# A vision-transformer layer on eight cores: packed V buffers, a fourth h and xn set, one pass in the last maximum, another order of the steps

### Which function is being tuned?

```python
h = concat(class_token, patches(x) @ W + b) + pos_embed
z = layernorm(h)
q, k, v = heads(z @ attn_w_qkv)                  # 12 heads of 16
a = relu(1 + qk + qk**2 / 2)                     # qk scaled; divided by its row sum
h = h + (a @ v) @ attn_w_proj + b_proj
z = layernorm(h)                                 # input of the second block
n = norm(z) * g1 + b1                            # g1, b1 by half
o = (softmax(q2 k2 / 4) @ v2) @ w_proj + b_proj  # small half: three masked variants, weighted and summed
z2 = z + o
m = gelu((norm(z2) * g2 + b2) @ w_fc1 + b_fc1) @ w_fc2 + b_fc2   # small half: three masked variants
out = h + z2 + m
```

### What was edited?

Each head takes 17 columns of the V buffers instead of 32 (a product still reads 32 columns, the last 15 of them those of the next head, or of the buffer's end, into rows that nothing reads). There are four h sets and four xn sets instead of three. The maximum steps of the last pair compute their products once. The list of steps is another one.

```diff
-H_SLOTS, Y_SLOTS = 3, PAIRS
-WORK_SETS, XT_SETS, IMG_SLOTS = 3, 2, 2
+H_SLOTS, Y_SLOTS = 4, PAIRS
+WORK_SETS, XT_SETS, IMG_SLOTS = 4, 2, 2
...
 def again(step):
 
     p, x, what, n = step
-    return 2 if (p, what) == (3, "max") else 0
+    return 0
...
 MERGE = """
-Q2 S R S A3 Q A3 S Q A E R2 S E R A S A2 E Q S E3 A4 E A E3 A E3 A R A I A2 B A2 E B A2 R B2 A2 B2 A2 E B3 Q E A3 E
-A E A2 E2 F A2 E2 A F E A3 I Q A F I A I A3 I E A F S I E2 F2 I F E2 A I2 F2 A5 Q A6 I A2 E2 I A E2 I2 S E2 A3 E3 A
-C A2 R C A C A C I A E A I C2 A2 E I E2 C3 E A3 E A E S E A E I A E I R I A J I2 A I A J2 A I2 E2 J E I A I J E3 A M
-E3 M E2 J I M E2 A M E M I J2 M J I2 E I2 E M I2 A E G E I E A M3 I4 E G E G2 E3 M3 G R G E2 G I3 M2 G M G I3 M I E
-M E M E M A N2 M N E I A M I2 M I A I2 M A I S N I M I N2 M A I A M2 A2 N3 E A I M2 I M2 D I M2 A2 I A5 M I E A M I
-M E2 D M2 E2 I2 D I2 D M2 K M K I E K I M2 E M2 I2 E K M I K2 D I E I2 M6 K E M E M3 K M2 E K M E2 I2 M I2 E2 I2 E2
-M2 I2 M2 O M2 O2 M D M I O M2 O I O M I2 M E2 O3 H E2 M2 E5 M2 E I M I H M H D H M3 I4 M2 I3 M3 L M L2 H2 L M6 L P H
-P3 L P2 L P
+Q2 S R A2 S A Q R S A Q A2 S R E2 A E R A3 E Q E2 A2 S A2 E2 I A2 E2 I E A2 E A E A R B A2 B2 A2 Q B A2 B A B A S E2
+B3 E Q E A2 E A2 E2 F A2 F E2 A4 I E A E I3 A3 F2 M I A S A I A F2 A E R A2 E I E I E M F A3 Q A F2 A2 E A3 S I E A3
+E2 I A I E2 M E A E A2 I3 E A E R C A E A E R C2 E A2 E M C A M2 A C A2 C E3 M2 C2 I E C I E2 A I A2 I A M2 J I2 E J
+E2 J I M A I E J E I E J E J I E S I E M E I J E J E A J M E A2 I4 M2 E3 M R A E I2 A G2 E2 G E I A I A E G I E2 G2
+E2 I G M2 G M2 I N G I2 N E2 I N A M I3 M2 E2 A M I2 N M E2 M N M I N M2 I N A I N A N I M I M A M A I A M I2 M2 I A
+S I A4 M2 A M2 A D I2 A4 I A2 M E3 M A M I M E D I2 M I E K M3 I K E I K I E D2 M E2 M K I M2 D I M K I M I K M K M
+I M E M2 K M E M E K E M E2 I M I3 E I E2 I E M3 I2 M I O M2 O2 M2 O M2 O I3 M2 D E H O E3 O3 E2 M E M3 E I M I2 H M
+H M D M I M2 I M2 M2 I H I M3 H2 M L4 M H M5 L P4 L P L P2
 """
...
-        vt = {x: sb(f"vt_{x}", [T, 4, HEADS, 32]) for x in "ab"}
+        vt = {x: sb(f"vt_{x}", [T, 4, HEADS * (HD + 1) + 32 - HD - 1]) for x in "ab"}
...
-                                          vt[home(p, x)][0:keys, 2 * i + u, 4 * g + qd, :],
+                                          vt[home(p, x)][0:keys, 2 * i + u, (4 * g + qd) * (HD + 1):(4 * g + qd) * (HD + 1) + 32],
...
-                nc.scalar.activation(vt[home(p, x)][:, 2 * n:2 * n + 2, :, 0:HD],
+                v_cols = vt[home(p, x)][:, 2 * n:2 * n + 2, 0:HEADS * (HD + 1)].rearrange("p u (h d) -> p u h d", h=HEADS)
+                nc.scalar.activation(v_cols[:, :, :, 0:HD],
...
-                    nc.gpsimd.memset(vt[x][:, :, :, :], 1.0).then_inc(constants_made, 1)
+                    nc.gpsimd.memset(vt[x][:, :, :], 1.0).then_inc(constants_made, 1)
```

More of the change, by code:

```diff
@@ L320 @@
 MERGE = """
-Q2 S R S A3 Q A3 S Q A E R2 S E R A S A2 E Q S E3 A4 E A E3 A E3 A R A I A2 B A2 E B A2 R B2 A2 B2 A2 E B3 Q E A3 E
-A E A2 E2 F A2 E2 A F E A3 I Q A F I A I A3 I E A F S I E2 F2 I F E2 A I2 F2 A5 Q A6 I A2 E2 I A E2 I2 S E2 A3 E3 A
-C A2 R C A C A C I A E A I C2 A2 E I E2 C3 E A3 E A E S E A E I A E I R I A J I2 A I A J2 A I2 E2 J E I A I J E3 A M
-E3 M E2 J I M E2 A M E M I J2 M J I2 E I2 E M I2 A E G E I E A M3 I4 E G E G2 E3 M3 G R G E2 G I3 M2 G M G I3 M I E
-M E M E M A N2 M N E I A M I2 M I A2 I M A I S N I M I N2 M A I A M2 A2 N3 E A I M2 I M2 D I M2 A2 I A5 M I E A M I
-M E2 D M2 E2 I2 D I2 D M2 K M K I E K I M2 E M2 I2 E K M I K2 D I E I2 M6 K E M E M3 K M2 E K M E2 I2 M I2 E2 I2 E2
-M2 I2 M2 O M2 O2 M D M I O M2 O I O M I2 M E2 O3 H E2 M2 E5 M2 E I M I H M H D H M3 I4 M2 I3 M3 L M L2 H2 L M6 L P H
-P3 L P2 L P
+Q2 S R A2 S A Q R S A Q A2 S R E2 A E R A3 E Q E2 A2 S A2 E2 I A2 E2 I E A2 E A E A R B A2 B2 A2 Q B A2 B A B A S E2
+B3 E Q E A2 E A2 E2 F A2 F E2 A4 I E A E I3 A3 F2 M I A S A I A F2 A E R A2 E I E I E M F A3 Q A F2 A2 E A3 S I E A3
+E2 I A I E2 M E A E A2 I3 E A E R C A E A E R C2 E A2 E M C A M2 A C A2 C E3 M2 C2 I E C I E2 A I A2 I A M2 J I2 E J
+E2 J I M A I E J E I E J E J I E S I E M E I J E J E A J M E A2 I4 M2 E3 M R A E I2 A G2 E2 G E I A I A E G I E2 G2
+E2 I G M2 G M2 I N G I2 N E2 I N A M I3 M2 E2 A M I2 N M E2 M N M I N M I2 N A I N A N I M I M A M A I A M I2 M2 I A
+S I A4 M2 A M2 A D I2 A4 I A2 M E3 M A M I M E D I2 M I E K M3 I K E I K I E D2 M E2 M K I M2 D I M K I M I K M K M
+I M E M2 K M E M E K E M E2 I M I3 E I E2 I E M3 I2 M I O M2 O2 M2 O M2 O I3 M2 D E H O E3 O3 E2 M E M3 E I M I2 H M
+H M D M I2 M I2 M2 I H I M3 H2 M L4 M H M5 L P4 L P L P2
 """
```

### What did one profiled run look like?

The page is one execution under the profiler, slowest core; times in us unless marked ns, Lnnn a source line. Parts: engine busy times, 40 slices in busy tenths (PEclk is TensorE's granted clock), DMA queues, the critical chain, the costliest instruction groups (busy, mean ns, idle before and its releaser), DMA issues.

```text
span 309.7 us, 7245 instructions; the slowest of 8 cores (304.4 to 309.7 us)
## 1 busy us (share of the span) xinstructions
PE 281.9 (91%) x2826; PEld 215.1 (69%) x2826; DVE 207.9 (67%) x503; ACT 170.1 (55%) x274; POOL 70.4 (23%) x54
## 2 busy tenths in 40 slices
PE   7898799979699999997999999998799989899995
PEld 6787677866477787785786776583578866658663
DVE  5169684566796478997469569897739764785502
ACT  1011486636216968242687887365784599656430
POOL 9012300181100620601247000005820004105000
PEclk9999999999969999996599999999979999999999
DMA  6866687023826807100005880000073000010212
GB/s 152 249 164 201 149 215 191 1 81 90 248 82 186 255 7 192 46 2 2 22 2 129 205 217 4 2 2 3 1 177 84 2 22 22 0 28 2 56 31 59
DMA packets 12678, 27.72 MB, mean 90 GB/s; under 512 B 3271, under 2 KB 7014, under 8 KB 12646
## 3 DMA queue, kind: packets, MB, share of 16 engines
q1 hardware_dynamic: 12646, 27.27, 33.4%
HBM read 10.63 MB, written 1.21 MB: 38 GB/s over the span
## 4 chain that ended last, share of the span: by engine, by line
PE 42%; issue 22%; DVE 14%; ACT 8%; POOL 7%; DMA 4%; SPq 2%; ACTq 0%; POOLq 0%
PE psum L647 31%; PE psum L827 6%; ACT probs L955 3%; POOL img L1013 3%; DMA img<-in_x 3%; PE psum L865 3%; DVE xn L1091 2%; DVE neg_max L1142 2%; POOL rstd_b L999 2%; PE psum L805 2%; DVE xT L1102 1%; ACT x_mlp L923 1%; DVE xn L1159 1%; DMA k_st_b<-qk_hi_b 1%; PE psum L893 1%
## 5 line engine op out<-in xcount | busy, mean ns | idle before, releaser
L955 ACT ACTIVATE probs<-psum 99x792 f32<-99x792 f32 x96 | 75.5, 832 | 33.9 <-PE psum L647 33.6
L999 POOL TENSOR_TENSOR rstd_b<-ve_b,neg_half 99x8 f32<-99x8 f32 (+1 forms) x8 | 10.9, 1356 | 164.0 <-DVE ve_b L1083 164.0
L1142 DVE TENSOR_REDUCE neg_max<-psum 99x4 f32<-99x788 f32 x48 | 44.2, 972 | 4.3 <-PE psum L647 4.1
L982 ACT ACTIVATE hid<-psum,bias_fc 128x396 f32<-128x396 f32 x48 | 27.0, 590 | 18.5 <-PE psum L827 18.3
L647 PE MATMUL psum<-w_tok,img 128*99 128x192 f32 x192 | 34.2, 330 | 2.9 <-DMA img<-in_x 2.8
L647 PEld LDWEIGHTS psum<-w_tok,img 128*99 128x99 f32 x192 | 30.3, 166 | 4.7 <-DMA img<-in_x 4.2
L827 PE MATMUL psum<-x_mlp,w_fc 128*128 128x396 f32 x132 | 30.2, 360 | 1.7 <-ACT hid L982 1.6
L926 ACT ACTIVATE xT<-psum 128x396 fp32r<-128x396 f32 (+1 forms) x24 | 11.2, 494 | 36.4 <-PE psum L805 36.3
L805 PE MATMUL psum<-ident,xn 99*64 99x99 f32 (+1 forms) x160 | 22.4, 273 | 4.8 <-DVE xn L1091 3.6
L827 PEld LDWEIGHTS psum<-x_mlp,w_fc 128*128 128x128 f32 x132 | 22.6, 188 | 4.8 <-ACT hid L982 2.4
L647 PE MATMUL psum<-hid,w_fc 128*32 128x396 f32 x288 | 25.6, 498 | 0.0
(11 more groups left out here) (126 smaller groups left out, 497.9 us busy)
## 6 DMA issues: line engine op xcount, KB each, us to landing
img<-in_x SPq DMA_DIRECT2D x14, 297.0 KB, 3.6
q_st_b<-qk_hi_b SPq DMA_DIRECT2D x16, 148.5 KB, 2.8
k_st_b<-qk_hi_b SPq DMA_DIRECT2D x16, 148.5 KB, 3.1
q_st_a<-qk_hi_a SPq DMA_DIRECT2D x16, 148.5 KB, 3.0
k_st_a<-qk_hi_a SPq DMA_DIRECT2D x16, 148.5 KB, 3.0
hid<-in_w_fc SPq DMA_DIRECT2D x3, 768.0 KB, 4.8
q_st_b<-qk_lo_b SPq DMA_DIRECT2D x8, 148.5 KB, 3.1
k_st_b<-qk_lo_b SPq DMA_DIRECT2D x8, 148.5 KB, 3.0
```

The source lines that it names most:

```text
L955: nc.scalar.activation(probs[:, 2 * (w % 2) + n % 2, :, :], psum[0:T, 2 * t:2 * t + 2, 0:TP], func, bias=bias)\
L982: nc.scalar.activation(hid[:, hid_slot(p, m, level), :], psum[:, place(t), 0:TP], ACT.Gelu, bias=bias_fc1[:, m:m + 1]).then_inc(sem[f"bank ...
L999: nc.gpsimd.tensor_tensor(rstd[k][:, first:2, :], ve[k][:, first:2, :], neg_half[:, 4 * first:8].rearrange("p (a b) -> p a b", b=4), ALU.p ...
L1142: nc.vector.tensor_reduce(dst, src, AX.X, ALU.max, negate=True).then_inc(sem[f"bank_read{t}"], 1)
```

### What were the times without the change?

| what | value |
|---|---|
| median of 3 runs | 310.18 us |
| the profiled execution: its time, its span | 311.74 us, 309.7 us |
| spans of the 8 cores | 304.4 to 309.7 us |
| granted TensorE clock, mean of each core | 0.961 to 0.978 of full speed |
| PE, products of TensorE (busy) | 281.9 us, 91%, 2826 |
| PEld, its weight loads | 215.1 us, 69% |
| DVE, VectorE | 207.9 us, 67% |
| ACT, ScalarE | 170.1 us, 55% |
| POOL, GpSimd | 70.4 us, 23% |
| chain that ended last: PE, issue, DVE, ACT, POOL | 42%, 22%, 14%, 8%, 7% |

### Faster or slower?

New time over old: 0.9691, so faster.

The changed kernel took 303.73 us (median of 5 runs) against 311.11 us for the kernel before, measured beside it. In two of its five runs one die ran at a lower granted clock than the other; the other three took 303.73, 299.28 and 300.97 us, and the ratio counts these alone: 0.9691, with a 95% interval of 0.9633 to 0.9749, or 9.6 us less.

A forecast was written before the change was run, and what follows sets the result against it. The prediction took TensorE to bound the kernel, with VectorE pacing it only at maxima. Its terms summed as 310.2 - 5 (repeated products) - 0.5 (idle time) - 0 (packed V) = 304.7 us, between 299 and 312.

The forecast's parts named there:

- the first term: Last maximum: computing its products once removes 96 x 58 ns = 5.5 us of TensorE work; counted as 5 us.
- the second: TensorE's idle time, 4.2 us from 80 to 120 us and 4.1 us from 200 to 240 us: 0.5 us counted.
- VectorE paces TensorE only where maxima are taken: Whole kernel: VectorE, busy about two thirds, sets TensorE's pace only at the maxima; no size of its own.
- Nothing for the buffers: Packed V changes a stride, not the products: 0; fourth h and xn sets only let the last pair start earlier.
- The way to the other side: Last maximum: TensorE starves without repeats, losing 3.6 us, and 6.8 us from 120 to 160 us: 315 us; slower by over 1%, 0.18.

### Why was the prediction right in its time, and where it missed?

The forecast was 304.7 us, 5.5 us under the 310.2 us of before; the kernel came out at 303.73 us, and by its ratio to the kernel before, 0.9691, 9.6 us under it. It was right that the change is faster, and about the repeats as a load that counts only where other work can take their place. Two of its terms had the wrong size, and one was missing. That 304.7 lies 1 us from 303.73 is partly luck: the first term was too large and the second too small, and the gain by the ratio is 9.6 us, not 5.5.

**The main cause is the new order of the steps.** With the order changed and the threefold products kept, the kernel took 0.977 of the time before; with the products computed once in the old order, 1.000; with the buffers alone, 0.998. At an equal mean clock of about 0.98 a core's span fell from 304.6 to 296.4 us, and that splits into 4.4 us for the first 80 us of the list and 3.8 us for the part from the last maximum on, together with its single products. In that last part four score steps of the third pair moved from ahead of the maximum to between its steps. The middle of the list saves nothing at equal clock, but it holds the clock: with the old middle each of the other two made the kernel slower, by 1.1% and 1.2%. What is left of the 9.6 us lies within the interval (about 1.8 us either way) or in the clock of the slowest core: the lowest of the eight mean clocks, averaged over the runs in the ratio, was 0.964 before and 0.970 after.

**The products taken out: forecast 5 us, measured 2.9 us.** The forecast priced 96 products at 58 ns, 5.5 us, and took nearly all of it. Putting the repeats back into the new list cost 2.9 us at equal clock. The stretch did not become shorter by the change (10.5 us before, 11.3 us after): other pairs' products moved into it, 82 of them instead of 37 (130 products from 222.2 to 233.6 us less the 48, 181 from 232.1 to 242.7 us less the 144), and VectorE's twelve reductions set its length. They did so before the change too (VectorE busy for 10.1 of its 10.6 us, and 10.7 of 11.4 after), not only once the products were gone, as the forecast had it. The new order of this part with the repeats still in brought another 1.1 us (300.4 to 299.3 us), so the forecast's term, taken as products and filling together, was 4.0 us.

**The waits removed by the new order: forecast 0.5 us, measured 4.4 us.** This is the term that was most off. The forecast looked for idle time between 80 and 120 us and between 200 and 240 us and found some 4 us in each, of which it counted little. The gain came from the first 80 us, where TensorE's idle time went from 10.4 to 6.2 us on two cores of the same clock, because embedding products of a later pair were laid into the waits for norms and transposes; those waits, for VectorE's results, fell from 3.8 to 0.6 us. The step that failed is the forecast's reading that VectorE paces TensorE only where maxima are taken. From 80 to 120 us nothing was won: 35.8 us busy before, 35.6 after.

**Nothing for the buffers: right.** Packed V and more sets with the old order took 0.9975 of the time before, with 1 in the interval, and the changed kernel with three xn sets instead of four took 0.9652, against 0.9691. The fourth h set could not be tried alone in the new list, which needs it to embed the last pair early, and the new order was not run with V unpacked.

**The way to the other side, half clock at a starved maximum, was real, and the order averted it.** The forecast held it possible that TensorE, without the repeats, would starve there as it does at 80 us and lose its clock. With the old list and the products computed once it did on five of eight cores: a median product of 352 to 368 ns instead of 252, and no gain in time. With the old list up to the maximum and the new one from there, the products again computed once, it did on seven of eight cores, with a maximum of 14.1 to 16.9 us, and the kernel was 1.2% slower. In the changed kernel's slowest core the clock was 1.00 through that stretch.

**The missing term was the granted clock of the rest.** The forecast treated the clock only as a risk. From 208 to 230 us all eight had a mean clock of 0.84 to 0.92. With the new middle of the list alone that gap was gone, the clock was 1.00 on every core in both places, every core had a mean clock of 0.981 or more, and the time was 0.987 of before, though at equal clock that kernel was no faster.

The Trainium skill, "TensorE: Matmul & The Clock Gate", Part 1 on the clock gate, says that the gate follows how busy the engine has been recently, and that the throttled state is the default from which activity releases it. The traces agree in direction: with the new ending behind the old middle 0.67 us and 0.52 us of work in 2 us were each followed by 0.50 on one core, while with the new middle 5.25 us in 6 were followed by 1.00. They also show that the busy time of a stretch did not settle it: almost the same time, 4.05 to 4.11 us in 6, was followed by half clock on three cores of the kernel before and by 1.00 on five.

What stays open is which of the steps in the middle close the gap at 138 us, and why half clock followed it on three cores and not on the others. The early steps of the last pair are there in the new order and not in the old one, but they were not moved by themselves.

### What carries over to other kernels?

Work drawn forward into one wait is missing where it stood before, and on TensorE the hole can cost more than the wait did, because half clock can follow it: two parts of this list, each worth about 4 us at equal clock, made the kernel 1.1% and 1.2% slower without the third part, the middle of the list. The second of these was run with the repeats out as well, so how much of its loss is theirs is not shown. So a change of order is judged as a whole, and its parts by the spans of cores with equal mean clock, beside the time.

Repeated products that keep the clock were here worth removing only with real work in their place: removed alone they gave a ratio of 1.000, with the new order around them 2.9 us. A stretch that another engine paces, like a maximum behind twelve reductions, is best used as a place for other work: here it went from 10.5 to 11.3 us and took in 82 other products instead of 37.

### What did the runs show of the hardware that was not expected?

Cores that run the same program on the same chip part ways at a single gap: behind the gap at 138 us of the kernel before three cores fell to half clock and five did not, and in one execution of the old list with the single maximum, three cores went through it with a median product of 255 ns and five with 352 to 368 ns. And a stretch at half clock may spare a core the next one: with the new ending alone, the only core that kept 253 ns through the last maximum was the one that had spent the stretch from 140 to 160 us at a clock of 0.66, and so came to it some 5 us later. That the delay was what saved it was not tested.
